# Constant tables loaded once in the attention, and four of eight shared-expert chunks placed behind the routed groups

### What is the reference?

```python
x = x + attention(layernorm(x))            # gated linear attention with decay, 8 heads of 64
x = x + mixture(layernorm(x))              # 8 experts, top 2, dense over all tokens
x = x + state_space(layernorm(x))          # rmsnorm, Win, conv of 4 taps, 16 states, Wout
# the last step, h = layernorm(x), N = 4096 tokens, 8 experts, capacity 1280:
logits = h @ router_w
combine, dispatch = top2_gating(logits, capacity)
expert_in = einsum('nec,nh->ech', dispatch, h)
hmid = silu(einsum('ech,ehf->ecf', expert_in, w1) + b1)
expert_out = einsum('ecf,efh->ech', hmid, w2) + b2
y = einsum('nec,ech->nh', combine, expert_out)
shared = silu(h @ sw1 + sb1) @ sw2 + sb2   # hidden 512
x = x + y + 0.1 * shared
```

### What does the change do?

A class `Fixed` holds the small tables of all stages for the whole program. ScalarE's queue issues the loads of nine of them in the attention, behind the weights; identity, `tpos` and `left` were loaded there already. The other stages have their loads of these and the waits for them taken out. In the routed stage `FIRST_SHARED = 4` chunks of the shared expert stay where they were, and chunks 4 to 7 follow the last routed group on TensorE and ScalarE, their additions woven between the weighing of the read-back rows. The second choice is read back into a buffer of its own, since XT is still needed.

```diff
+class Fixed:
+    def __init__(self, S, t):
...
+        self.late = [(self.rank, t["rank"]), (self.router0, t["router0"]), (self.router1, t["router1"]),
+                     (self.before, t["before"]), (self.restart, t["restart"]), (self.place, t["place"]),
+                     (self.ab, t["a_cols_b"]), (self.ac, t["a_rows_c"]), (self.own, t["own"])]
...
         # attention, ScalarE
             for dst, src in ((WQ, wq), (WK, wk), (WV, wv), (WG, wg), (WO, wo)):
                 act.dma_start(dst[:, :], src).then_inc(s["loaded"], 16)
+            for dst, src in fixed.late:
+                act.dma_start(dst[:, :], src).then_inc(s["late_in"], 16)
...
         # mixture, routed stage (the state space likewise), SyncE and TensorE
-            for dst, src in loads:
-                sp.dma_start(dst[:, :], src).then_inc(s["loaded"], 16)
...
-            pe.wait_ge(s["loaded"], 16 * len(loads))
...
         # routed stage
-        back = [XN, XT]
+        back = [XN, S.sb("second_back", CHUNKS * WIDE)]
...
             shared_hidden(1)
-            for c in range(1, CHUNKS):
-                if c + 1 < CHUNKS:
+            for c in range(1, FIRST_SHARED):
+                if c + 1 < FIRST_SHARED:
                     shared_hidden(c + 1)
                 shared_output(c)
...
             slot_turn(SLOT_TURNS - 1, True)
+
+            shared_hidden(FIRST_SHARED)
+            pe.wait_ge(s["e_outs"], 2 + SLOT_TURNS * EXPERTS)
+            for c in range(FIRST_SHARED, CHUNKS):
+                if c + 1 < CHUNKS:
+                    shared_hidden(c + 1)
+                shared_output(c)
...
         # ScalarE, behind the routed groups
+            act.wait_ge(s["e_outp"], 2 + SLOT_TURNS * EXPERTS)
+            shared_gate(FIRST_SHARED)
+            shared_gate(FIRST_SHARED + 1)
+            shared_kept(FIRST_SHARED)
+            for c in range(FIRST_SHARED + 1, CHUNKS):
+                if c + 1 < CHUNKS:
+                    act.wait_ge(s["s_outp"], c)
+                    shared_gate(c + 1)
+                scaled(2 * (c - FIRST_SHARED) - 2)
+                shared_kept(c)
+                scaled(2 * (c - FIRST_SHARED) - 1)
+            for c in range(2 * (CHUNKS - FIRST_SHARED) - 2, CHUNKS):
+                scaled(c)
...
         # VectorE, behind the routed groups
+            weighed(0)
+            for c in range(FIRST_SHARED, CHUNKS):
+                shared_added(c)
+                weighed(c - FIRST_SHARED + 1)
+            for c in range(CHUNKS - FIRST_SHARED + 1, CHUNKS):
+                weighed(c)
```

More of the change, by code:

```diff
@@ L70, in of_chunk @@
         return last
+class Fixed:
+    def __init__(self, S, t):
+        self.ident, self.rank, self.router0, self.router1 = (
+            S.sb("ident", P), S.sb("rank", 8 * TILES), S.sb("router0", 8), S.sb("router1", 8))
+        self.before, self.restart, self.place = S.sb("before", P), S.sb("restart", 2 * 8 * TILES), S.sb("place", 8 * TILES)
+        self.left, self.tpos = S.sb("left", 1), S.sb("tpos", P)
+        self.ab, self.ac, self.own = S.sb("AB", 32 * 17), S.sb("AC", 32 * 17), S.sb("own", 8)
+        self.late = [(self.rank, t["rank"]), (self.router0, t["router0"]), (self.router1, t["router1"]),
+                     (self.before, t["before"]), (self.restart, t["restart"]), (self.place, t["place"]),
+                     (self.ab, t["a_cols_b"]), (self.ac, t["a_rows_c"]), (self.own, t["own"])]
 class Front:
@@ L127, in transpose, with attention_phase @@
         mm.then_inc(self.turned, 1)
-def attention_phase(nc, xs, of, x, wq, wk, wv, wg, bg, wo, decay_all, decay_pair, ident_d, lag_d, causal_d, tpos_d, left_d,
+def attention_phase(nc, xs, of, fixed, x, wq, wk, wv, wg, bg, wo, decay_all, decay_pair, ident_d, lag_d, causal_d, tpos_d, left_d,
                     queue, results):
@@ L134, in attention_phase @@
         S = Scope(nc, ctx, "attn")
-        ident, lag, causal, tpos = S.sb("ident", P), S.sb("lag", P), S.sb("causal", P), S.sb("tpos", P)
-        left = S.sb("left", 1)
+        ident, lag, causal, tpos = fixed.ident, S.sb("lag", P), S.sb("causal", P), fixed.tpos
+        left = fixed.left
         WQ, WK, WV, WG, WO = (S.sb(n, HD) for n in ("WQ", "WK", "WV", "WG", "WO"))
@@ L162, in attention_phase @@
         into = proj + av
-        names = ("loaded tables_in first_in x_loaded stat neg_abs exped logged lg_ready tables gmul xT proj "
+        names = ("loaded late_in tables_in first_in x_loaded stat neg_abs exped logged lg_ready tables gmul xT proj "
                  "zeroed cleared exp phi gate v ktr kd qd score a av den rden y stp state ytr yT out res").split()
@@ L193, in _ @@
             sp.wait_ge(s["cleared"], 16 * CHUNKS * 2)
+            sp.wait_ge(s["late_in"], 16 * len(fixed.late))
         @block.scalar
@@ L528, in first_largest, with mixture_phase @@
     chain(dve.tensor_tensor(mask, eq, spread(best), ALU.is_equal))
-def mixture_phase(nc, xs, of, name, hidden, act_fn, router, w1, w2, ident_d, rank_d):
+def mixture_phase(nc, xs, of, name, hidden, act_fn, fixed, w1, w2):
     with ExitStack() as ctx:
@@ L536, in mixture_phase @@
         HB = hidden // P
-        ident, rank = S.sb("ident", P), S.sb("rank", EXPERTS * TILES)
-        R = S.sb("router", EXPERTS)
+        ident, rank, R = fixed.ident, fixed.rank, fixed.router0
         W1, W2 = S.sb("W1", nexp * hidden), S.sb("W2", nexp * HB * P)
@@ L550, in mixture_phase @@
         outp = [S.bank(f"outp{k}") for k in range(2)]
-        s = {n: S.sem(n) for n in "loaded columns whole lg_mm lg_out chain expd recip gcol hid act outp acc".split()}
-        loads = [(ident, ident_d), (rank, rank_d), (R, router)]
+        s = {n: S.sem(n) for n in "columns whole lg_mm lg_out chain expd recip gcol hid act outp acc".split()}
         late = [(W1, w1), (W2, w2)]
@@ L678, in _ @@
                 logits_kept(CHUNKS // 2 - 1, k)
-            dve.wait_ge(s["loaded"], 16 * len(loads))
             dve.wait_ge(s["lg_out"], CHUNKS + 2)
@@ L722 @@
 ROW = D + 1
+FIRST_SHARED = 4
 NOWHERE = 4.0 * BATCH * SEQ
@@ L725, with routed_phase @@
 SHARED_WEIGHT = 0.1
-def routed_phase(nc, xs, of, queue_in, results, out, router, w1, w2, b1, b2, sw1, sw2, sb1, sb2, ident_d, rank_d, before_d,
-                 restart_d, place_d, left_d, tpos_d):
+def routed_phase(nc, xs, of, queue_in, results, out, fixed, w1, w2, b1, b2, sw1, sw2, sb1, sb2):
     with ExitStack() as ctx:
@@ L737, in routed_phase @@
         NE = EXPERTS * TILES
[L738 to L741, removed]
+        ident, rank, R, before, restart = fixed.ident, fixed.rank, fixed.router1, fixed.before, fixed.restart
+        place, left, tpos = fixed.place, fixed.left, fixed.tpos
         lane, steps = S.sb("lane", 1), S.sb("steps", CAPACITY // P)
@@ L766, in routed_phase @@
         outp = [S.bank(f"outp{k}") for k in range(2)]
-        s = {n: S.sem(n) for n in ("loaded shared_in late_in columns kept lg_mm lg_out chain expd exped masked prefix slots "
+        s = {n: S.sem(n) for n in ("shared_in late_in columns kept lg_mm lg_out chain expd exped masked prefix slots "
                                    "s_hid s_act s_outp s_evac dispatched "
@@ L772, in routed_phase @@
         saved = [S.sem(f"saved{k}") for k in range(4)]
-        loads = [(ident, ident_d), (R, router), (rank, rank_d), (before, before_d), (restart, restart_d),
-                 (place, place_d), (left, left_d), (tpos, tpos_d)]
         shared_loads = [(SW1, sw1), (SW2, sw2), (SB1, sb1), (SB2, sb2)]
@@ L913, in _ @@
             pe.wait_ge(s["late_in"], 16 * len(late))
-            pe.wait_ge(s["s_evac"], CHUNKS)
+            pe.wait_ge(s["s_evac"], FIRST_SHARED)
             def turned(i, e):
@@ L1008, in _, with scaled @@
                         last.then_inc(s["e_act"], 1)
-            for c in range(CHUNKS):
+            def scaled(c):
                 act.wait_ge(*arrived[c])
@@ L1111, in _, with shared_added @@
             chain(dve.tensor_tensor(w_b[:, :], w_b[:, :], best[:, :], ALU.mult))
-            for c in range(CHUNKS):
+            def shared_added(c):
                 sh, xc_ = shared[:, c * WIDE:(c + 1) * WIDE], xs[:, c * WIDE:(c + 1) * WIDE]
@@ L1118, in _ @@
                 chain(dve.scalar_tensor_tensor(xc_, sh, SHARED_WEIGHT, xc_, ALU.mult, ALU.add))
+            for c in range(FIRST_SHARED):
+                shared_added(c)
             dve.sem_inc(s["e_turned"], 4)
@@ L1161, in _, with weighed @@
             slot_turn(SLOT_TURNS - 1, last=True)
-            for c in range(CHUNKS):
+            def weighed(c):
                 dve.wait_ge(*arrived[c])
@@ L1183, with state_space_phase @@
 RMS_EPS = 1e-6
-def state_space_phase(nc, xs, of, scratch, norm_w, win, b_in, conv_w, conv_b, a_rows_c, a_cols_b, wout, b_out,
-                      ident_d, own_d):
+def state_space_phase(nc, xs, of, scratch, fixed, norm_w, win, b_in, conv_w, conv_b, wout, b_out):
     with ExitStack() as ctx:
@@ L1191, in state_space_phase @@
         PAD = TAPS - 1
```

(20 more changed lines are left out.)

### Where does the old version spend its time?

How to read it: one execution, slowest core, us unless ns; L and a number is a source line. 1 busy time by engine, 2 the same in 40 slices (tenths; PEclk the granted TensorE clock), 3 DMA queues, 4 the chain that set the end, 5 groups by cost and what they waited for, 6 DMA issues and landing times. The chain is left out here.

```text
span 1356.9 us, 23256 instructions
## 1 busy us (share of the span) xinstructions
PE 1179.2 (87%) x8052; PEld 968.2 (71%) x8052; DVE 715.0 (53%) x1667; ACT 450.5 (33%) x995; POOL 404.8 (30%) x338
## 2 busy tenths in 40 slices
PE   6999999999977999999688888999986990599990
PEld 2877787778765767777676777999976670499990
DVE  6675667676654333333899967456336720122224
ACT  6123303331322333333144563211341540244442
POOL 2022202120210000000787500245702177355553
PEclk9999999999988999999799999999997995699995
DMA  8200000000010000000100030000003111222206
GB/s 290 100 0 0 0 0 0 0 0 0 0 68 1 0 0 0 0 0 0 29 1 1 1 34 1 1 1 1 0 0 127 58 52 50 66 70 70 67 26 186
DMA packets 45455, 44.17 MB, mean 33 GB/s; under 512 B 10707, under 2 KB 39380, under 8 KB 44888
## 3 DMA queue, kind: packets, MB, share of 16 engines
q1 hardware_dynamic: 38928, 33.60, 8.3%
q0 software_dynamic: 4608, 8.37, 1.9%
q10 hardware_dynamic: 1872, 1.58, 0.4%
HBM read 23.52 MB, written 21.13 MB: 33 GB/s over the span
## 5 line engine op out<-in xcount | busy, mean ns | idle before, releaser
L711 DVE SCALAR_TENSOR_TENSOR xs<-moe_outp,moe_gcol,xs 128x128 f32 x256 | 72.0, 344 | 147.3 <-PE moe_outp L613 147.3
L613 PEld LDWEIGHTS moe_outp<-moe_W,moe_hT 128*128 128x128 f32 x1024 | 124.8, 194 | 27.4 <-issue 27.1
L605 PE MATMUL moe_hid<-moe_XT,moe_W 128*128 x256 | 122.7, 602 | 9.2 <-ACT moe_hT L646 8.5
L613 PE MATMUL moe_outp<-moe_W,moe_hT 128*128 128x128 f32 x1024 | 125.0, 277 | 0.0
L1005 ACT ACTIVATE routed_hT<-routed_hid,routed_B 128x256 f32<-128x256 f32 x160 | 67.2, 471 | 129.7 <-PE routed_hid L929 128.8
L646 ACT ACTIVATE moe_hT<-moe_hid 128x512 f32<-128x512 f32 x128 | 69.6, 595 | 121.0 <-DVE xs L711 117.9
L262 POOL TENSOR_TENSOR attn_qd<-attn_qT,attn_qpow 128x512 f32<-128x512 f32 x32 | 52.8, 1652 | 185.2 <-DVE attn_qT L435 185.2
L1295 POOL TENSOR_TENSOR ssm_turn_buf<-ssm_RB,ssm_own 128x512 f32<-128x512 f32 x56 | 71.0, 1294 | 113.3 <-DVE ssm_H L1709 97.7
L844 POOL DMA_INDIRECT results<-routed_outs,routed_target x80 | 77.8, 973 | 84.1 <-DVE routed_outs L1142 70.5
L85 POOL MEMSET norm_mhalf<- 128x32 f32 x4 | 0.5, 125 | 338.7 <-POOLq L533 254.5
L1341 PE MATMUL ssm_pb<-ssm_RC,ssm_turn_buf 128*128 128x128 f32 x576 | 78.5, 279 | 1.9 <-POOL ssm_turn_buf L1295 1.9
(11 more groups left out here) (286 smaller groups left out, 2420.9 us busy)
## 6 DMA issues: line engine op xcount, KB each, us to landing
queue_in<-attn_empty SPq DMA_DIRECT2D x8, 645.0 KB, 8.1
routed_rows<-queue_in SPq DMA_DIRECT2D x40, 129.0 KB, 2.2
results<-attn_zero SPq DMA_DIRECT2D x8, 512.0 KB, 9.4
routed_W<-m1w SPq DMA_DIRECT2D x2, 2048.0 KB, 11.4
xs<-x SPq DMA_DIRECT2D x8, 256.0 KB, 4.4
moe_W<-m0w SPq DMA_DIRECT2D x2, 1024.0 KB, 5.8
routed_XN<-results SPq DMA_DIRECT2D x8, 256.0 KB, 5.2
routed_XT<-results SPq DMA_DIRECT2D x8, 256.0 KB, 5.5
```

What stands on the lines that cost most here:

```text
L605: pe.matmul(hid[k % 3][:, :], W1[:, (e * HB + m) * P:(e * HB + m + 1) * P], XT[:, bass.ds(i * WIDE, WIDE)], start=True, stop=True).then_in ...
L613: mm = pe.matmul(outp[e % 2][:, b * P:(b + 1) * P], hT[e % 2][:, m * WIDE + b * P:m * WIDE + (b + 1) * P], W2[:, (e * HB + m) * P:(e * HB ...
L711: last = dve.scalar_tensor_tensor(xb, outp[e % 2][:, b * P:(b + 1) * P], gcol[:, b * nexp + e:b * nexp + e + 1], xb, ALU.mult, ALU.add)
```

### What were the times without the change?

| | before |
|---|---|
| device time, median of 3 | 1358.05 us |
| the profiled execution: time, and its span | 1358.74 us, span 1356.9 us |
| TensorE busy over the span | 1179.2 us (87%) |
| 64 scatters into the queue, GpSimd busy | 64.0 us, mean 1001 ns |
| 80 scatters of results, GpSimd busy | 77.8 us, mean 973 ns |
| TensorE busy, 1061 to 1121 us (shared expert) | 57.94 us, granted clock 1.00 |
| TensorE busy, 1121 to 1169 us | 0.75 us, granted clock 0.53 |
| TensorE busy, 1169 to 1322 us (routed groups) | 152.54 us, granted clock 0.98 |
| TensorE busy, 1322 to 1357 us (reading back, storing) | 0.00 us |

### Did it help?

Slower: a run takes 0.91% more time than it did.

The changed kernel takes 1371.02 us (median of 7 runs, 1366.94 to 1372.77), the kernel before, run beside it, 1357.95 us (8 runs). The ratio is 1.0091, with a 95% interval of 1.0080 to 1.0103: 0.9% slower, some 12 to 13 us (10.9 to 14.0 by the interval).

The account below looks back on a forecast made before the run. The prediction took GpSimd's 64 scatters to set the routed stage's end; 1358.05 us plus 11.3 for the tail plus 1.4 for the tables gave 1370.8, less a few tenths: 1370.5 us, range 1363 to 1377.

Parts of the forecast that it names:

- That the shared expert is not what the routed groups wait for: Start of the routed groups: set by GpSimd's 64 scatters; moving four shared chunks only lengthens TensorE's 47.6 us of idle time.
- a smoother dispatch: Dispatch by the scatters into the queue: a few tenths of a us saved, taking the sum from 1370.8 to 1370.5 us.
- The length of the tail: Behind the last routed group at 1322.0: the end of the span moves from 1356.9 to about 1368.2, plus 11.3 us.
- A shared chunk on TensorE: Behind the routed groups: one chunk's half products take 3.60 and 3.73 us, 7.3 in all; four take 29.3 us.
- VectorE's two additions: Behind TensorE's last shared chunk: an eviction of 0.6 us, then two additions of 1.4 us with their waits, until 1353.4.
- The weighing of four chunks: Behind the last shared addition: 1.84 us each beside GpSimd, the first nearer 1.1, until 1360.
- The last 6.9 us: From the end of GpSimd's last addition to the end of the span: 6.9 us, as before the change.
- TensorE's clock in the tail: TensorE's clock behind the routed groups: left open, one of two reasons given for the range of 1363 to 1377 us.
- The tables: Loaded once in the attention: almost nothing saved in the routed stage; nine more issues on ScalarE's queue delay the attention 1.4 us.
- VectorE is held by GpSimd's power: Routed stage: TensorE's 8.5 us table wait ends at 1042.9, but VectorE is held until 1043.9 anyway.
- The strongest way to the other side: Four chunks vanish in the 35 us tail and the 8.5 us table wait was real: about 1350 us; chance of faster 0.05.

### Why was the prediction right?

The main cause: four chunks of the shared expert were taken from a stretch in which TensorE was waiting anyway, and put behind the last routed group, where they are on the path to the end. The kernel took 1371.02 us instead of 1357.95. With only this move made, it took 1369.39 us against 1358.21 of the kernel before beside it (1.0082 times), and TensorE's wait for the queue grew from 47.6 to 74.8 us while the first routed group started at the same time within 1.1 us. What follows the routed groups grew from 34.9 to 46.0 us.

**That the shared expert is not what the routed groups wait for** was right. GpSimd's 64 scatters, 1.28 us apart, keep the groups waiting until 1169.3. It was shown by leaving out 48 of the 64: the start came forward by 41.4 us with all eight chunks ahead and by 63.4 us with four moved. With so few scatters the kernel with four chunks moved is the faster one by 6.9 us (1310.33 against 1317.25), since only then is the shared expert, with its last addition on VectorE, the later of the two. The few tenths that the forecast took off for a smoother dispatch had no row behind them; in the traces the 64 scatters take 81.5 to 81.6 us from the first start to the last with two or four chunks moved and 82.2 to 82.3 with all eight ahead.

**The length of the tail** was forecast as 46.2 us from the last routed group to the end of the span (1322.0 to 1368.2) and is 46.0 (1323.2 to 1369.2). Before it was 34.9, so it grew by 11.1 where 11.3 was the sum. Inside it the terms miss a little and cancel. A shared chunk on TensorE was taken as 7.3 us and is 7.0, since the ends of two kinds of products overlap in the rows: four end 28.0 us after the groups, not 29.3. VectorE's two additions end 2.4 us behind TensorE, as against 2.1. The weighing of four chunks takes 7.4 us against 6.6: GpSimd's additions are 2.08 us apart there, 1.26 us of its own work and 0.82 us of waiting for VectorE, and the forecast had 1.84, read from the last two chunks alone; the trace of the kernel before showed 2.08 too, in GpSimd's additions at 1340.17 and 1342.25. The last 6.9 us, from GpSimd's last addition to the end of the span, are the same. TensorE's clock in the tail, which the forecast left open, was granted at 1.00. The terms are those of the forecast, but that their misses (-1.3, +0.3 and +0.8 us) cancel is luck, and so is part of the agreement of 1370.5 with 1371.02 us; single runs lay between 1366.94 and 1372.77.

TensorE's 28 us do not all show, since the read-back runs beside them; the weighing behind the last shared addition shows in full. With two chunks moved instead of four the kernel took 1362.38 us, 1.4 us over the median of the kernel that has only the tables changed (1360.99): TensorE is done at 1335.9, while the rows are still being read back, and little is left but two additions. With four, TensorE ends at 1351, when before the change the whole weighing was done at 1348.6.

**The tables** were forecast to save nothing and to cost 1.4 us at the start. They cost 1.3 there (the attention's first copy at 14.27 us, not 12.94). That they save nothing in the routed stage also held. The forecast said that VectorE is held by GpSimd's power there; the waits shown with it do not tell that, but the traces do: TensorE's wait of 8.5 us for a table became one of 6.6 us for VectorE's tokens, VectorE waits 1.99 us for GpSimd's power in both, and its third group of tokens is begun 6.88 us after the first in both.

The kernel with the tables alone is 2.3 us slower (1.0 to 3.7). The interval holds the 1.3 us of the start, so a further cost of the tables is possible, not shown, and the traces do not place it. With the tables alone VectorE's first routed normalization starts 4.5 us later than in the kernel before (1044.25 and 1039.79), but kernels that do the same up to that point differ by up to 3.9 us there in their single traces (1040.4 to 1044.3 with early tables, 1039.8 to 1042.2 without). From there to the last slot it is 40.3 to 40.4 us in all five traces with early tables, and 40.1, 38.6 and 38.6 us in the three with the stage's own loads; yet from that normalization to the first routed group the kernel with the tables alone needs 128.7 us and the kernel before 129.5. The shorter time goes together with TensorE's clock: in the two traces with 38.6 us the granted clock was 1.00 from 7 to 14 us behind the first normalization; with the tables alone it was 0.56 there, and in the kernel before 0.62. Whether the tables have a part in when it rises was not tried and stays open.

**The strongest way to the other side**, that the four chunks vanish in the 35 us of reading back and storing and that the wait for tables was real, did not happen in either half: of two moved chunks nearly all vanishes, of four it does not, and behind the wait for the table stood another.

### What carries over to other kernels?

Before moving work away from in front of a stage, look at which wait ends last there: here TensorE already idled 47.6 us before the stage, so having less to do there gained nothing, and the work cost 11 us where it went. With a quarter of the scatters the same move gained 6.9 us. The room in a tail is not the tail's length: it ends where the engine that consumes the moved work still has its own queue to work off, here 7.4 us of weighing behind the last shared addition; two chunks cost 2 us, four cost 11. Where two engines hold each other up, take a step's cost from a row in which both are at work: a chunk of weighing is 1.14 us alone and 2.08 beside GpSimd. Loads that are hidden behind another wait were not worth moving to the program's first microseconds, where the issuing engine is needed: nine issues of 0.45 us delayed the attention by 1.3 us.

### What did the runs show of the hardware?

VectorE and GpSimd slowed each other when both added SBUF tensors. An addition of 128x512 took VectorE 0.69 us alone and 1.63 beside GpSimd; GpSimd's own took 1.26 alone and 1.77 beside it; one of the weighing steps of 128x128 took 0.34 us as a rule and up to 1.37. The Trainium skill, "SBUF — State Buffer", section "SBUF: two separate sides", says that the two share one pair of ports as an exclusive lock when VectorE reads two SBUF inputs and GpSimd reads SBUF: the one that comes second waits for the whole instruction of the other. The rows agree in kind, since 1.37 is near 0.34 plus most of GpSimd's 1.26, and single steps are hit while their neighbours are not. So do the sums: with the weighing done first, two additions of VectorE and one of GpSimd came every 2.52 us, and alone they take 0.69, 0.69 and 1.26, which is 2.64: they hardly overlap. Putting the weighing ahead of the shared additions shortened nothing that could be told from the spread.

The scatters are paced by GpSimd itself: 0.97 us busy as a rule and 0.30 us between them in which the profile shows no wait, 1.28 us each. The 64 of them took from 1081.1 to 1163.4 us with eight shared chunks on TensorE beside them and from 1084.3 to 1165.9 with four.
